# Repeating x over the partitions by transposes into a PSUM bank, and the farthest pairs as a fifth equal chunk

## The edit

x is copied four times side by side in `xe` (ScalarE, a second copy of 128x384), and four transposes instead of one then write x, repeated over the partitions, into the whole PSUM bank `xt_ps`. VectorE reads the repeated x there; the buffer `x_here` and its DMA go. ScalarE copies 64 partitions by 512 columns of the bank to `xt`, and one DMA instead of two writes them to `x_rows`. The farthest pairs become a fifth chunk of 128x512, loaded like the others, multiplied on VectorE and taken by one matmul instead of four smaller ones; GpSimd's `far_product` goes. Some slots move, and the second group's transpose now stands behind the first group's chunks.

```diff
-ORDER = [0, 1, 2, 4, 3]
-        xe = sb("xe", [P, STEPS, FIELDS])
-        xt = sb("xt", [P, 2, P])
-        x_here = sb("x_here", [P, 2, COLS])
+        xe = sb("xe", [P, STEPS, SHIFTS, FIELDS])
+        xt = sb("xt", [P, 2, COLS])
-        z = sb("z", [P, 2, FULL, COLS])
-        z_far = sb("z_far", [P, 2, P])
+        z = sb("z", [P, 2, CHUNKS, COLS])
...
-                for turn in range(2):
-                    rows = x_rows[par, turn * FIELDS:(turn + 1) * FIELDS, :].rearrange("f (c b) -> c f b", b=P)
-                    sp.dma_start(rows, xt[:, par, :]).then_inc(x_rows_out, 16)
-                sp.wait_ge(x_rows_out, count(2 * 16, g, 2 * 16 - 1))
...
-                sp.dma_start(x_here[:, par, :], bass.AP(rows.tensor, rows.offset, [[0, SHIFTS], fields, [1, COLS]]))\
-                    .then_inc(x_here_in[par], 16)
+                rows = x_rows[par, :, :]
+                sp.dma_start(rows, xt[0:2 * FIELDS, par, :]).then_inc(x_rows_out, 16)
+                sp.wait_ge(x_rows_out, count(16, g, 15))
                 for k in range(CHUNKS):
...
+                    there = bass.AP(rows.tensor, rows.offset + k * SHIFTS * COLS,
+                                    [[COLS, SHIFTS], [COLS, FIELDS], [1, COLS]])
+                    sp.dma_start(z[:, par, k, :], there).then_inc(x_there_in[par][k], 16)
...
-            def far_product(pair, group):
-
-                par = group % 2
-                pool.wait_ge(x_there_in[par][ORDER.index(FULL)], (pair * GROUPS_PER_TILE + (group // 2 + 1)) * 16)
-                pool.tensor_tensor(z_far[:, par, :], xt[:, par, :], z_far[:, par, :], ALU.mult).then_inc(z_far_ready, 1)
...
-        Z_SLOT = [1, 2, 6, 11]
-        HI_SLOT = [4, 6, 8, 15]
-        LO_SLOT = [4, 6, 9, 15]
+        Z_SLOT = [1, 2, 6, 10, 12]
+        HI_SLOT = [4, 6, 8, 12]
+        LO_SLOT = [4, 6, 9, 13]
...
             def copy_xe(g):
 
+                if not is_first(g):
+                    act.wait_ge(xs_ready, count(1, g, -1))
...
-                act.activation(xe[:, :, :], src, ACT.Copy).then_inc(xe_ready, 1)
+                act.activation(xe[:, :, 0, :], src, ACT.Copy).then_inc(xe_made, 1)
+                act.wait_ge(xe_made, count(1, g, 0))
+                first = xe[:, :, 0, :]
+                again = bass.AP(first.tensor, first.offset, [*first.ap[0:2], [0, SHIFTS - 1], first.ap[2]])
+                act.activation(xe[:, :, 1:SHIFTS, :], again, ACT.Copy).then_inc(xe_ready, 1)
...
-                act.activation(xt[:, g[1] % 2, :], xt_ps[:, 0:P], ACT.Copy).then_inc(xt_ready, 1)
+                act.activation(xt[0:2 * FIELDS, g[1] % 2, :], xt_ps[0:2 * FIELDS, :], ACT.Copy).then_inc(xt_ready, 1)
...
             def product(g, i):
...
-                    dve.wait_ge(x_here_in[par], (g[0] + (g[1] // 2 + 1)) * 16)
-                dve.wait_ge(x_there_in[par][k], (g[0] + (g[1] // 2 + 1)) * 16)
-                dve.tensor_tensor(chunk(par, k), x_here[:, par, :], chunk(par, k), ALU.mult).then_inc(z_ready, 1)
+                    dve.wait_ge(xt_ready, count(1, g, 0))
+                dve.wait_ge(x_there_in[par][i], (g[0] + (g[1] // 2 + 1)) * 16)
+                dve.tensor_tensor(z[:, par, i, :], xt_ps[:, :], z[:, par, i, :], ALU.mult).then_inc(z_ready, 1)
...
             def transpose_x(g):
...
-                    pe.wait_ge(xt_ready, count(1, g, -1))
-                pe.transpose(xt_ps[:, 0:P], xe[:, :, :].rearrange("p c f -> p (c f)"), ident[:, :]).then_inc(xt_made, 1)
+                    pe.wait_ge(z_ready, count(CHUNKS, g, -1))
+                for c in range(STEPS):
+                    last = pe.transpose(xt_ps[:, c * P:(c + 1) * P], xe[:, c, :, :].rearrange("p s f -> p (s f)"),
+                                        ident[:, :])
+                last.then_inc(xt_made, 1)
...
-                if ORDER[k] == FULL:
-
-                    pe.wait_ge(z_far_ready, count(1, g, 0))
-                    for c in range(STEPS):
-                        last = pe.matmul(c_ps[:, c * P:(c + 1) * P], w0_sum[:, FULL + c, :], z_far[:, g[1] % 2, :],
-                                         start=False, stop=False)
+                if k == FULL:
+                    pe.wait_ge(z_ready, count(CHUNKS, g, k))
+                    last = pe.matmul(c_ps[:, :], w0_sum[:, k, :], z[:, g[1] % 2, k, :], start=False, stop=True)
...
-            for g in ((0, 0), (0, 1)):
-                transpose_x(g)
+            transpose_x((0, 0))
             pe.wait_ge(w0_ready, 1)
             for k in range(CHUNKS):
                 multiply_chunk((0, 0), k)
+            transpose_x((0, 1))
```

More of the change, by code:

```diff
@@ L46 @@
 CHUNKS = FULL + 1
-ORDER = [0, 1, 2, 4, 3]
 SHIFTS = P // FIELDS
-SPLIT = [k for k in range(CHUNKS) if ORDER[k] != FULL]
 ZCOLS = FULL * P
@@ L123, in dlrm_tower @@
         emb_d = emb[:, :, :, :].rearrange("p t f d -> p t d f")
-        xe = sb("xe", [P, STEPS, FIELDS])
-        xt = sb("xt", [P, 2, P])
-        x_here = sb("x_here", [P, 2, COLS])
+        xe = sb("xe", [P, STEPS, SHIFTS, FIELDS])
+        xt = sb("xt", [P, 2, COLS])
         xs = sb("xs", [P, 2, STEPS, FIELDS])
-        z = sb("z", [P, 2, FULL, COLS])
-        z_far = sb("z_far", [P, 2, P])
+        z = sb("z", [P, 2, CHUNKS, COLS])
         z_hi = sb("z_hi", [P, 2, COLS], F32R)
         z_lo = sb("z_lo", [P, 2, COLS], F32R)
-        w0_sb = z[:, 1, :, :].rearrange("p a (b n) -> p (a b) n", n=N1).rearrange("p (w c) n -> p w c n", w=2)
-        w0_sum = sb("w0_sum", [P, FULL + STEPS, N1])
+        w0_sb = z[:, 1, 0:FULL, :].rearrange("p a n -> p (a n)")[:, 0:2 * CHUNKS * N1]\
+            .rearrange("p (w c n) -> p w c n", w=2, n=N1)
+        w0_sum = sb("w0_sum", [P, CHUNKS, N1])
         w0_hi = sb("w0_hi", [P, FULL, N1], F32R)
@@ L164, in dlrm_tower @@
         z2 = z[:, 1, 2:4, :].rearrange("p a (t n) -> p (a t) n", n=N2)
-        y_sb = x_here[0:1, :, :].rearrange("p a n -> p (a n)")
+        y_sb = xt[0:1, :, :].rearrange("p a n -> p (a n)")
         flat_scaled = scaled[:, :, :].rearrange("p a n -> p (a n)")
@@ L174, in dlrm_tower @@
         h1 = [emb[:, :, :, :].rearrange("p t f d -> p (t f d)").rearrange("p (o b) -> p o b", b=HALF),
-              z[:, 0, :, :]]
+              z[:, 0, 0:HID1 // P, :]]
         h1_hi, h1_lo = ([w[:, a * 4 * HALF:(a + 1) * 4 * HALF].rearrange("p (o b) -> p o b", b=HALF) for a in range(2)]
@@ L203, in dlrm_tower @@
         w1_ready = sem("w1_ready")
+        xe_made = sem("xe_made")
         xe_ready = sem("xe_ready")
@@ L207, in dlrm_tower @@
         x_rows_out = sem("x_rows_out")
-        x_here_in = [sem("x_here_in_even"), sem("x_here_in_odd")]
         x_there_in = [[sem(f"x_there_in_{parity}{k}") for k in range(CHUNKS)] for parity in ("even", "odd")]
@@ L212, in dlrm_tower @@
         z_ready = sem("z_ready")
-        z_far_ready = sem("z_far_ready")
         z_hi_ready = sem("z_hi_ready")
@@ L254, in dlrm_tower @@
         order_in = {(0, 0): 1, (0, 1): 2, (1, 0): 3, (1, 1): 4}
-        def chunk(par, k):
-            return z_far[:, par, :] if ORDER[k] == FULL else z[:, par, ORDER[k], :]
         @block.sync
@@ L266, in spread_x @@
                 par = g[1] % 2
-                for turn in range(2):
-                    rows = x_rows[par, turn * FIELDS:(turn + 1) * FIELDS, :].rearrange("f (c b) -> c f b", b=P)
-                    sp.dma_start(rows, xt[:, par, :]).then_inc(x_rows_out, 16)
-                sp.wait_ge(x_rows_out, count(2 * 16, g, 2 * 16 - 1))
-                rows, fields = x_rows[par, :, :], [COLS, FIELDS]
-                sp.dma_start(x_here[:, par, :], bass.AP(rows.tensor, rows.offset, [[0, SHIFTS], fields, [1, COLS]]))\
-                    .then_inc(x_here_in[par], 16)
+                rows = x_rows[par, :, :]
+                sp.dma_start(rows, xt[0:2 * FIELDS, par, :]).then_inc(x_rows_out, 16)
+                sp.wait_ge(x_rows_out, count(16, g, 15))
                 for k in range(CHUNKS):
[L278 to L281, removed]
+                    there = bass.AP(rows.tensor, rows.offset + k * SHIFTS * COLS,
+                                    [[COLS, SHIFTS], [COLS, FIELDS], [1, COLS]])
+                    sp.dma_start(z[:, par, k, :], there).then_inc(x_there_in[par][k], 16)
             sp.dma_start(index[:, 0, :], ids[0:P, :]).then_inc(index0_in, 16)
@@ L291, in _ @@
                          w0_b[P:ZCOLS, :].rearrange("(c p) n -> p c n", p=P)).then_inc(w0_in, 16)
-            for c in range(STEPS):
-                rows = slice(c * FIELDS, c * FIELDS + PAIRS - ZCOLS)
-                sp.dma_start(w0_sb[rows, 0, FULL + c, :], w0_a[ZCOLS:PAIRS, :]).then_inc(w0_in, 16)
-                sp.dma_start(w0_sb[rows, 1, FULL + c, :], w0_b[ZCOLS:PAIRS, :]).then_inc(w0_in, 16)
+            for half, w in ((0, w0_a), (1, w0_b)):
+                sp.dma_start(w0_sb[0:PAIRS - ZCOLS, half, FULL, :], w[ZCOLS:PAIRS, :]).then_inc(w0_in, 16)
             sp.dma_start(w1_sb.rearrange("p (h n) -> p h n", n=N2),
@@ L375, in two_tiles @@
                             pool.wait_ge(index_ready, tile + 1)
```

(50 more changed lines are left out.)

## The computation

```python
e = stack([tbl_f[ids[:, f]] for f in range(32)], axis=1)   # 1024 x 32 fields x 32 dims
x0 = prev = e
for W in (filter_0, filter_1):                             # 32*32 x 128, then 32*128 x 128
    z = einsum('bhd,bmd->bhmd', x0, prev)                  # every pair (h, m), for each sample and dim
    prev = relu(einsum('bpd,pn->bnd', z.reshape(b, h * m, d), W))
    outs.append(prev)
h = concatenate([sum(concatenate(outs, 1), -1), dense_ctx], 1)
h = maximum(h @ W_top1 + b_top1, 0)
h = maximum(h @ W_top2 + b_top2, 0)
y = h @ W_top3
```

## Baseline

| | before |
|---|---|
| median of 3 runs (lowest to highest) | 2246.05 us (2243.26 to 2254.12) |
| the profiled execution's own time; its span | 2240.3 us; 2238.3 us |
| TensorE matmul busy (PE) | 1864.3 us, 83% |
| TensorE weight load busy (PEld) | 1432.2 us, 64% |
| VectorE busy (DVE) | 1962.9 us, 88% |
| ScalarE busy (ACT) | 1441.4 us, 64% |
| GpSimd busy (POOL) | 1676.2 us, 75% |
| mean granted clock of TensorE, share of full speed | 0.94 |
| chain that ended last, by engine | DVE 46%, issue 29%, PE 18% |
| DMA | 106.27 MB in 81849 packets |

### Its profile

How to read it: one execution, slowest core, us unless ns; L and a number is a source line. 1 busy time by engine, 2 the same in 40 slices (tenths; PEclk the granted TensorE clock), 3 DMA queues, 4 the chain that set the end, 5 groups by cost and what they waited for, 6 DMA issues and landing times.

```text
span 2238.3 us, 37670 instructions
## 1 busy us (share of the span) xinstructions
PE 1864.3 (83%) x7616; PEld 1432.2 (64%) x7616; DVE 1962.9 (88%) x4708; ACT 1441.4 (64%) x4899; POOL 1676.2 (75%) x1166
## 2 busy tenths in 40 slices
PE   0588888888888888988888898898898898889898
PEld 0466666666666666766666676676676676667675
DVE  3588988888988888988888898888899888889895
ACT  1366666666667666666766766666676676667675
POOL 7288767788678886888777886778877887666672
PEclk9999999899999999999999999989999999999999
DMA  3111111111111111111111111111111111111100
GB/s 82 61 51 57 33 52 54 38 51 52 39 51 55 40 50 54 41 46 57 45 43 55 53 39 50 56 39 49 58 44 42 55 50 40 52 53 39 45 28 1
DMA packets 81849, 106.27 MB, mean 47 GB/s; under 512 B 9073, under 2 KB 39377, under 8 KB 81666
## 3 DMA queue, kind: packets, MB, share of 16 engines
q1 hardware_dynamic: 73474, 100.52, 13.1%
q0 software_dynamic: 8192, 4.21, 2.0%
HBM read 96.31 MB, written 8.39 MB: 47 GB/s over the span
## 4 chain that ended last, share of the span: by engine, by line
DVE 46%; issue 29%; PE 18%; POOL 2%; DMA 2%; DVEq 2%; ACT 1%; SPq 1%; POOLq 0%; ACTq 0%
DVE part_v L608 21%; DVE z L571 11%; PE g_ps L782 4%; DVE part_v L619 4%; PE g_ps L784 4%; PE g_ps L783 4%; PE c_ps L763 3%; DVE part_v L605 3%; DVE z_lo L576 3%; POOL emb L331 2%; DVE part_v L623 2%; DVEq L607 1%; DMA z<-x_rows 1%; PE c_ps L757 1%; DVE sum L629 1%
## 5 line engine op out<-in xcount | busy, mean ns | idle before, releaser
L469 ACT ACTIVATE scaled<-g_ps,xs 128x128 f32<-128x128 f32 x4352 | 1213.8, 391 | 149.3 <-PE g_ps L784 143.0
L782 PE MATMUL g_ps<-w_hi,p_hi 128*128 128x512 f32 x2048 | 858.6, 419 | 161.4 <-DVE part_v L608 158.0
L608 DVE SCALAR_TENSOR_TENSOR part_v<-g_ps,xs,part_v 128x128 f32<-128x128 f32 x3328 | 917.6, 339 | 4.8 <-PE g_ps L784 2.6
L344 POOL TENSOR_TENSOR scaled<-scaled 128x1024 f32<-128x1024 f32 x256 | 643.0, 2512 | 323.3 <-ACT scaled L469 320.5
L783 PE MATMUL g_ps<-w_lo,p_hi 128*128 128x512 f32 x2048 | 830.1, 405 | 0.0
L784 PE MATMUL g_ps<-w_hi,p_lo 128*128 128x512 f32 x2048 | 830.1, 405 | 0.0
L782 PEld LDWEIGHTS g_ps<-w_hi,p_hi 128*128 128x128 f32 x2048 | 404.0, 197 | 303.6 <-DVE part_v L608 214.7
L453 ACT ACTIVATE z_hi<-z 128x512 fp32r<-128x512 f32 x256 | 167.7, 655 | 485.3 <-DVE z L571 464.3
L784 PEld LDWEIGHTS g_ps<-w_hi,p_lo 128*128 128x128 f32 x2048 | 403.1, 197 | 91.3
L783 PEld LDWEIGHTS g_ps<-w_lo,p_hi 128*128 128x128 f32 x2048 | 405.3, 198 | 76.7
L571 DVE TENSOR_TENSOR z<-x_here,z 128x512 f32<-128x512 f32 x256 | 362.4, 1434 | 42.3 <-DMA z<-x_rows 42.3
(11 more groups left out here) (92 smaller groups left out, 900.6 us busy)
## 6 DMA issues: line engine op xcount, KB each, us to landing
z<-x_rows SPq DMA_DIRECT2D x256, 256.0 KB
x_here<-x_rows SPq DMA_DIRECT2D x64, 256.0 KB
x_rows<-xt SPq DMA_DIRECT2D x128, 64.0 KB
emb<-tbl,index POOLq DMA_INDIRECT x256
z_far<-x_rows SPq DMA_DIRECT2D x64, 64.0 KB
z<-W_top SPq DMA_DIRECT2D x2, 512.0 KB
z<-w_a SPq DMA_DIRECT2D x1, 256.0 KB
z<-w_b SPq DMA_DIRECT2D x1, 192.0 KB
```

Source lines behind the costliest of these rows:

```text
L344: pool.tensor_tensor(buf[:, 0:1024], buf[:, 0:1024], buf[:, 1024:2048], ALU.add).then_inc(tree, 1)
L469: last = act.activation(scaled[:, c, (at * HPB + j) * N2:(at * HPB + j + 1) * N2], bank[:, j * N2:(j + 1) * N2], ACT.Copy, scale=xs[:, g[1 ...
L608: op = dve.scalar_tensor_tensor(out=run, in0=src, scalar=by, in1=run, op0=ALU.mult, op1=ALU.add)
L782: pe.matmul(to, hi, w_hi, start=True, stop=False)
```

## Forecast, written ahead of the run

The prediction took VectorE to set the loop's pace: 2246 us, less 150 for the products, plus 8 for a later start and 15 for new waits, about 2119 us; it predicted 2118 us, range 2075 to 2165 us.

## Timing with the edit

New time over old: 1.1002, so slower.

| | before | after |
|---|---|---|
| median (lowest to highest), 10 runs each | 2246.46 us (2234.45 to 2273.26) | 2467.58 us (2465.11 to 2477.58) |
| ratio after / before, 95% interval | | 1.1002 (1.0975 to 1.1028) |
| span of the profiled execution | 2238.3 us | 2458.7 us |
| VectorE busy / the rest of the span | 1962.9 / 275.4 us | 1956.5 / 502.2 us |
| mean granted clock of TensorE | 0.94 | 0.906 |

The change makes the kernel 10% slower. The rest of the span is the span minus VectorE's busy time: VectorE is busy for as long as before, and 226.8 us more idle, which is all that the span grew by (220.4 us).

A forecast was written before the change was run, and what follows sets the result against it.

The forecast's parts named there:

- the term for new waits between TensorE and VectorE: In the loop, with VectorE quicker, TensorE and VectorE come close; new waits between them were priced at 10 to 25 us.
- what the change does to VectorE's work counts nearly in full: VectorE sets the loop's pace and waits for no other engine in its only large gap, 185.9 us of issue.
- The products of x and shifted x: On VectorE, five products reading PSUM at 0.68 us each save 2.3 us a group, about 150 us over 64 groups.
- the remaining SBUF instructions may meet GpSimd more often: VectorE's other instructions working from SBUF may meet GpSimd more often; named as a point against, with no size given.
- VectorE and GpSimd do get in each other's way when both work from SBUF: Reading of the product's times on VectorE: 0.68 us alone, two in 3.99 us beside GpSimd's addition.
- The way to the other side that the prediction named: GpSimd still holds up products read from PSUM; a fifth at 1.43 us adds 92 us, about 2340 us; slower given 0.04.
- The estimated 8 us of a later start: The second group's transpose behind the first group's chunks delays the start once, by an estimated 8 us.
- The transposes, ScalarE's longer copies and the DMAs: Three more transposes on TensorE, about 0.8 us a group; ScalarE's longer copies and the swapped DMAs lie off the path.

## Looking back

### Why the prediction was wrong

The prediction was 2118 us with a range of 2075 to 2165 us; the measured time is 2467.58 us, on the other side of 2246 us.

**The main cause of the loss** is the new place of the last of the four split chunks. Its low part, which VectorE makes by a subtraction, moved from slot 15 to 13, and its matmuls from slot 19 to 16. There the subtraction, with both inputs in SBUF, starts 0.38 us into GpSimd's large addition and takes 2.49 us on average instead of 1.03 us, and TensorE, which takes its slots in order, stands 4.03 us a group for it instead of 0.25 us. The banks run dry: VectorE's waits for them rise from 5.7 us to 192.0 us, most of the 227 us of idle time that it gains in a span that grew by 220 us. Two runs show it. With that chunk alone put back to slots 15 and 19, the rest of the change kept, the kernel took 2248.0 us (ratio to before 1.0009, 0.9981 to 1.0037). With only that one subtraction reading PSUM, at the new slots, it took 2312.8 us, 155 us less than the kernel after (this run leaves out that one's true low part).

Collision and place are two costs. In the new kernel with all four subtractions reading PSUM, so that none is held up, the matmuls at slot 16 instead of 18 still cost 146 us (2205.0 against 2059.1 us). The old kernel with the new slots, where that subtraction took 0.68 us, stayed at 2245.0 us. Why it bears the place was not isolated; its products still took 1.29 us each, so VectorE's own work may have set its pace.

**The step that failed first** was the term for new waits between TensorE and VectorE, 10 to 25 us, which was set without a word on the slots. VectorE's waits for TensorE's banks alone grew by 186 us, and they came from the slots of the last split chunk. The diff showed the low part two slots earlier. Its matmuls came three slots earlier without a changed `M_SLOT`, because `ORDER` went: three slots were left between the two where there had been four. The far pairs, which wait for no low part, moved from in front of this chunk to behind it; in the run of 2248.0 us they are still behind it, so that order alone does not make the loss.

**The second step** was "what the change does to VectorE's work counts nearly in full". The products of x and shifted x did fall by 150 us as forecast (362.4 to 212.4 us, 680 ns each, against the 0.68 us that was priced). But other instructions of VectorE were now held up by GpSimd: 170 of the 256 subtractions took over 0.8 us, before 93. The text did say that the remaining SBUF instructions may meet GpSimd more often, and priced it at nothing. With the chunk's slots put back, 149 subtractions were held up; the subtractions and the joining of the parts took 114 us more than before, and VectorE's idle time was 38 us longer; together that is the whole 150 us. With all four subtractions reading PSUM and the chunk's matmuls at slot 18 the kernel took 2059.1 us, 187 us below the kernel before: then the gain comes through, and the subtractions are 75 us shorter than before as well. Why the other subtractions get longer when the products get shorter is argued, not shown: a product that waited for GpSimd to finish may also have moved what stood behind it into GpSimd's pause.

**What held.** VectorE and GpSimd do get in each other's way when both work from SBUF, and one input in PSUM takes VectorE out of it: two subtractions of two kernels, each starting 0.38 us into GpSimd's large addition, took 2.51 us with both inputs in SBUF and 0.68 us with one in PSUM. The Trainium skill's page "SBUF — State Buffer", in the section "Who interferes with whom", says that a VectorE instruction with two SBUF inputs contends with a GpSimd instruction that reads SBUF, that the pair of ports the two engines share is an exclusive lock, and that a VectorE instruction with at most one SBUF input, outside the "2-port perf modes", does not contend. This trace agrees: in the kernel after, each of the 163 subtractions that began under an addition of GpSimd and took over 0.8 us ended 0.55 us behind that addition (0.547 to 0.561 us), however early it had begun, and the 49 that met no addition took 0.67 to 0.69 us. So in these kernels a collision costs what is left of GpSimd's addition and about 0.55 us. The way to the other side that the prediction named, products from PSUM that GpSimd still holds up, did not happen.

**Smaller terms.** The estimated 8 us of a later start did not come: the first accumulation of layer 2 starts at 82.94 us, before at 86.37 us, though VectorE then waits 4.13 and 1.95 us for the second group's rows (before 1.19 us). The transposes, ScalarE's longer copies and the DMAs were not tried one by one; all of them are in the run of 2248.0 us, so together with the gain and what the other instructions took of it they come out even. How much of the loss is the lower clock was not isolated either: in the 4 us behind the stands the granted clock was 0.61 on average (before, at the same place, 0.97), behind the stand at 1052 us matmuls came 0.43 us apart instead of 0.23 us, and over the span the clock fell from 0.94 to 0.906.

### What to carry to other kernels

When one engine's instruction is taken out of a collision, ask which of its neighbours will inherit it: the saving counts in full only if the instructions behind it do not also work from the same memory beside the same partner. Read every slot number of a diff as a distance between the maker and the user, counted in the buffers that the user may fill meanwhile; here TensorE stood 4.03 us a group for a late instruction of 2.49 us once that distance was used up. And when a kernel gets slower with all of its parts as fast as forecast, compare each engine's idle time before its groups: here VectorE's busy time was the same to 6 us, and 186 of the 227 us that it was more idle were waits for TensorE's banks.

### What the runs showed of the hardware that was not expected

A subtraction of 0.68 us took up to 3.13 us beside GpSimd's additions, which follow each other within a group at some 0.1 us. Its length goes by how much of the addition is left: in all 163 cases that began under one it ended 0.55 us behind it, to within some 0.01 us. The seven longest began just ahead of the recorded start of the addition, while GpSimd's gather was still running, and waited for the whole addition all the same. So the mean over a kernel (974 ns before, 1596 ns after) says little about any one slot: in the kernel after it goes from 1.07 us for the second chunk to 2.49 us for the fourth. Behind the stand of 3.84 us TensorE's granted clock was 0.57 over the next 4 us, mostly its lower level, and matmuls came 0.43 us apart instead of 0.23 us, so for TensorE that stand cost more than its length.
